# Moving VectorE's add of the attention output rows ahead of the FFN's normalisation and gated products

**Profiler page.** The page is one execution under the profiler, slowest core; times in us unless marked ns, Lnnn a source line. Parts: engine busy times, 40 slices in busy tenths (PEclk is TensorE's granted clock), DMA queues, the critical chain, the costliest instruction groups (busy, mean ns, idle before and its releaser), DMA issues.

```text
span 1976.3 us, 37984 instructions
## 1 busy us (share of the span) xinstructions
PE 1629.2 (82%) x13323; PEld 1165.4 (59%) x13323; DVE 1227.3 (62%) x3746; ACT 1069.7 (54%) x2751; POOL 906.9 (46%) x668
## 2 busy tenths in 40 slices
PE   5999996899989966889887788999976675958777
PEld 5999994566666643334544466666654554636655
DVE  3555555777777734555763787766654985636565
ACT  3565654688777724556543578777762112314332
POOL 1333334676666511233443776666622674432035
PEclk9999998899999986899876899999998896968989
DMA  5000000111111100000000111111100001210012
GB/s 203 1 1 1 1 1 9 29 31 27 26 26 25 26 6 0 1 1 1 1 1 1 23 32 27 26 26 26 26 20 0 0 0 33 25 30 1 1 43 22
DMA packets 41082, 38.64 MB, mean 20 GB/s; under 512 B 21944, under 2 KB 32192, under 8 KB 40512
## 3 DMA queue, kind: packets, MB, share of 16 engines
q1 hardware_dynamic: 35264, 32.02, 6.2%
q0 software_dynamic: 5632, 4.20, 1.7%
HBM read 13.14 MB, written 4.20 MB: 9 GB/s over the span
## 4 chain that ended last, share of the span: by engine, by line
PE 37%; DVE 17%; issue 14%; ACT 10%; POOL 7%; POOLq 0%; DMA 0%; DVEq 0%; ACTq 0%; SPq 0%
PE ps L682 4%; ACT arena L977 3%; PE ps L328 3%; PE ps L502 3%; PE ps L483 3%; PE ps L492 2%; PE ps L695 2%; PE ps L598 2%; ACT arena L1114 2%; PE ps L495 2%; PE ps L900 2%; PE ps L908 2%; PE ps L586 2%; DVE arena L1618 2%; POOL arena L2263 1%
## 5 line engine op out<-in xcount | busy, mean ns | idle before, releaser
L977 ACT ACTIVATE arena<-ps 128x512 f32<-128x512 f32 (+4 forms) x670 | 357.2, 589 | 309.5 <-PE ps L328 106.8
L1214 ACT ACTIVATE arena<-ps 128x320 f32<-128x320 f32 (+4 forms) x256 | 132.5, 561 | 137.4 <-PE ps L682 134.5
L1610 DVE CUSTOM_DVE_ANT_0 arena<-ps,consts,g_ss 128x128 f32<-128x128 f32 x512 | 145.6, 347 | 97.3 <-PE ps L483 96.8
L1114 ACT ACTIVATE arena<-arena,g_small 128x128 f32<-128x128 f32 x512 | 198.7, 406 | 0.5
L2192 POOL TENSOR_TENSOR arena<-arena,consts 128x512 f32<-128x512 f32 (+1 forms) x64 | 93.5, 1462 | 195.8 <-ACT arena L1214 195.7
L2213 POOL TENSOR_TENSOR arena<-arena 128x512 f32<-128x512 f32 x64 | 81.8, 1278 | 193.3 <-DVE arena L1618 193.3
L682 PE MATMUL ps<-arena 32*128 32x160 f32 (+4 forms) x1024 | 122.3, 468 | 20.8 <-ACT arena L1214 10.2
L328 PE MATMUL ps<-consts,arena 128*128 128x128 f32 x400 | 80.7, 340 | 70.6 <-POOL arena L2171 19.8
L1617 DVE TENSOR_TENSOR arena<-ps,tabs 128x512 f32<-128x512 f32 x128 | 87.8, 686 | 53.4 <-ACT arena L1083 45.8
L502 PE MATMUL ps<-weights,arena 128*128 128x512 f32 x128 | 78.6, 699 | 51.0 <-DVE Y L1633 51.0
L328 PEld LDWEIGHTS ps<-consts,arena 128*128 128x128 f32 x400 | 57.1, 173 | 105.4 <-POOL arena L2171 24.6
(11 more groups left out here) (256 smaller groups left out, 4176.7 us busy)
## 6 DMA issues: line engine op xcount, KB each, us to landing
arena<-arena SPq DMA_DIRECT2D x112, 128.0 KB, 2.3
weights<-in_w SPq DMA_DIRECT2D x1, 5069.0 KB, 24.3
weights<-in_w SPq DMA_DIRECT2D x1, 2052.0 KB, 12.7
arena<-Y SPq DMA_DIRECT2D x64, 32.0 KB
arena<-Y SPq DMA_DIRECT2D x64, 31.8 KB
consts<-in_c SPq DMA_DIRECT2D x1, 1278.0 KB, 8.9
sorted_rows<-X SPq DMA_DIRECT2D x1, 1024.0 KB, 5.1
X<-sorted_rows SPq DMA_DIRECT2D x4, 256.0 KB, 3.8
```

The source lines that it names most:

```text
L977: copy = lambda o, i: act.activation(o, i, ACT.Copy)
L1114: last = act.activation(g_p[:, n % 2, 4 * hf + i, :], g_sc[:, 4 * hf + i, :], ACT.Exp, scale=-1.0, bias=g_mn[:, h:h + 1], accum_out=g_rs[: ...
L1214: act.activation(b_p[:, U % 2, 2 * gp:2 * gp + 2, at:at + n], ps[:, b:b + 2, 0:n], ACT.Exp, scale=float(HD) ** -0.5).then_inc(s.b_exp, 1)
L1610: last = dve.tensor_tensor_reduce(g_sc[:, 4 * hf + i, :], ps[:, 4 + hf, i * P:(i + 1) * P], C("mask_f" if n % NT else "mask_f0"), g_ss[:, ...
```

**Timings so far.**

| What | Value |
|---|---|
| time, median of 3 runs | 1979.46 us (1974.05 to 1980.69) |
| time of the profiled execution | 1978.14 us |
| its span in the trace | 1976.3 us |
| PE busy | 1629.2 us, 82% |
| DVE busy | 1227.3 us, 62% |
| ACT busy | 1069.7 us, 54% |
| POOL busy | 906.9 us, 46% |
| PE's share of the chain that ended last | 37% (DVE 17%, issue 14%, ACT 10%) |

**Task.**

```python
h = shift_token(x)
q, k, v = split(h @ wqkv)              # 8 heads of 64
q, k = rotary(l2norm(q) * qs, l2norm(k) * ks)
o = local_attention(q, k, v)           # windows of 64 rows, each sees itself and the one before
x = x + o @ wo                         # the output rows; this addition is what moves
h = layernorm(shift_token(x)) @ w1 + b1
a, g = split(h)
x = x + (a * gelu(g)) @ w2 + b2
```

**Patch.** In VectorE's loop over the steps, `add_out(t - 2)` stood behind the gated products, ahead of `norm_out`. Now it has one of three places: in steps of lag 10 ahead of `sums`, in steps of lag 12 (and not 10) behind `add_down`, in all others directly behind `sums`. Each step still has one such add.

```diff
                     if live(t + 2):
                         rope_q(t + 2)
+                    if live(t - 2) and at_step(t, 10):
+                        add_out(t - 2)
+                    if live(t + 2):
                         sums(t + 2)
+                    if live(t - 2) and not at_step(t, 10) and not at_step(t, 12):
+                        add_out(t - 2)
                     if at_step(t, 7):
                         need(dve, gs.hnt, m0 + group)
                         norm_apply(1, g_hn, g_h, gs.h2)
...
                     if at_step(t, 12):
                         add_down((t - 12) // 4)
+                    if live(t - 2) and at_step(t, 12) and not at_step(t, 10):
+                        add_out(t - 2)
                     for lag, half, c in FFN_STEPS:
                         if half == 1 and at_step(t, lag):
                             mid((t - lag) // 4, c)
-                    if live(t - 2):
-                        add_out(t - 2)
                     if live(t - 1):
                         dve.wait_ge(gs.dve_step, stepped.n)
                         norm_out(t - 1)
```

**After the run.** Faster: a run takes 1.7% less time than it did.

| | before | after |
|---|---|---|
| time, median | 1979.71 us (1974.05 to 1980.69, 4 runs) | 1943.32 us (1939.72 to 1950.96, 4 runs) |
| ratio | | 0.9827, 95% interval 0.9811 to 0.9843 |
| time and span of the profiled execution | 1978.14 and 1976.3 us | 1945.41 and 1943.6 us |
| PE busy | 1629.2 us, 82% | 1622.5 us, 83% |
| DVE busy | 1227.3 us, 62% | 1223.0 us, 63% |

The account below looks back on a forecast made before the run. TensorE was taken to set the pace in both windowed-attention stages, waiting for VectorE; 10 x 1.75 + 12 x 1.4 is 34 us, clock may add 6, other waits take some back: 1944 us, from 1928 to 1962.

Parts of the forecast that it names:

- The step of lag 10, with the first two gated products: Windowed-attention steps with the first two gated products: earlier add lets projection and scores start sooner, about 1.75 us each, ten steps.
- The clock: Scores behind the projection in steps of the first two gated products: shorter idle may hold it, up to 0.6 us each.
- The step of lags 7 and 11, behind that one: Next step: add runs when normalisation began, projection soon after, scores about 1.4 us sooner, in twelve steps.
- the rest: Steps without FFN work and the other stages: predicted to stay as they were.
- the way in which the prediction said that the time could end slower: Add waiting for output rows holds up sums, GpSimd's roots pace the next step: 0.5 us in 22 steps, 1990 us.

**Why the prediction was nearly right in sum, and where a step of it was not.**

**What caused the gain.** The change freed TensorE from waiting ahead of the projection of the values, and thereby also held its clock. The wait for the add fell from 51.0 to 12.1 us; of these 38.9 us, 14.3 came back as a wait of the scores for the gated products. By the lengths of the steps, 24.2 us of the gain is less waiting and 11.3 us is clock, and one step near the end of each stage took back 1.7 us in all. With the add early but the projection held back until the gated products and the normalised rows were done, the kernel took 1974.83 us against 1976.89: of the gain 2 us were left, 5 at most, so it is TensorE's wait at the projection that matters. The forecast was 1944 us, the time 1943.32; that the two are so close is in part luck, since two steps of the forecast missed in opposite directions.

In the rows below L502 is the projection of the values, L483 the scores, L1633 the add, L561 the output rows and L1654 the gated products.

**The step of lag 10, with the first two gated products: mis-sized.** The prediction gave ten such steps 1.75 us each, 17.5 us, read from one step. In that step the projection took 2.08 and the scores 1.72 us, at the lower clock. In three of the ten both ran at full clock, as in this one of the kernel before:

```profile
629.92 1.10 PE L483 MATMUL ps<-arena 64*64 64x128 f32 x32
...
641.23 1.12 PE L502 MATMUL ps<-weights,arena 128*128 128x512 f32 x2 [1.96 <-DVE Y L1633]
642.29 1.10 PE L483 MATMUL ps<-arena 64*64 64x128 f32 x32
```

The idle time is the same, 1.96 us. At full clock such a step, from its scores to the next, took 12.36 us before (12.37 in this one) and 11.53 after, so moving the add gives it 0.83 us: the wait of 1.95 us less the 1.12 us for which the scores now wait for the gated products. Ten steps make 8.3 us, not 17.5. About 0.95 us of the 1.75 was the projection's low clock, which the prediction counted with the wait.

**The clock: more than its own term.** The prediction set "up to 0.6 us" on the scores for the clock, 6 us in all, and held it uncertain. With the wait filled by useless transposes, and nothing else changed, the kernel took 1961.94 us, 15 to 17 us less, and the steps that the wait touches became 11.3 us shorter. TensorE's granted clock over 200 us of the first stage rose from 0.97 to 1.00 with it, as with the change. This and the step above offset each other: 17.5 us, or 23.5 with the uncertain 6, was forecast for both, and 8.3 + 11.3 = 19.6 measured. In the trace of the kernel before, the low clock met seven of the ten steps. The scores behind the projection took 0.62 to 0.89 us over their 1.10 there, 5.7 us in all, near the 6 of that term; the projections took 3.4 us more than at full clock, not the 9.2 us that the 17.5 held; the 2.2 us that are left fell on other matmuls, for which the prediction had no term. The Trainium skill, in "TensorE: Matmul & The Clock Gate", Part 1, says that a gate passes a share of the clock's pulses by how busy TensorE has been of late, and that the lower level is the default. The traces agree: work that nobody reads took the low clock away, and the time with it.

**The step of lags 7 and 11, behind that one: as forecast.** Twelve steps at 1.4 us were to give 16.8 us. At full clock a step of lag 11 took 11.42 us before and 10.02 after, 1.40; the first of lag 7 in each stage, which has no gated product, gave 0.97 (10.77 to 9.80). Ten of the first and two of the second make 15.9 us.

**A step not foreseen.** The prediction counted the steps that have both a projection and FFN work, and gave the rest nothing. In step 30 of each stage there are gated products but no projection left, so the early add helps nobody, and VectorE stands for the output rows ahead of the gated products. The kernel before:

```profile
680.32 1.61 DVE L1654 SCALAR_TENSOR_TENSOR arena<-ps,weights,arena 128x512 f32<-128x512 f32 x2 [1.18 <-ACT arena L1150]
682.89 0.29 DVE L1633 TENSOR_TENSOR Y<-Y,ps 128x128 f32<-128x128 f32 x1 [0.96 <-PE ps L561]
...
683.87 1.10 PE L483 MATMUL ps<-arena 64*64 64x128 f32 x32
```

and after:

```profile
664.61 0.29 DVE L1633 TENSOR_TENSOR Y<-Y,ps 128x128 f32<-128x128 f32 x1 [3.86 <-PE ps L561]
...
664.93 1.36 DVE L1654 SCALAR_TENSOR_TENSOR arena<-ps,weights,arena 128x512 f32<-128x512 f32 x2
...
666.43 1.10 PE L483 MATMUL ps<-arena 64*64 64x128 f32 x32 [0.78 <-DVE arena L1654]
```

VectorE waits 3.86 us for the output rows, the products come behind, and the scores wait 0.78 us for them. The step grew from 8.27 to 9.12 us, 1.7 us in both stages. This is close to the way in which the prediction said that the time could end slower, an add that waits for the output rows and holds up what stands behind it. The prediction expected it at the sums, with GpSimd's roots pacing the next step; in the 22 steps no wait of VectorE's for these roots shows, and it came true here only, at the gated products. The Trainium skill ("Trainium Architecture — The Big Picture", section "Inside one NeuronCore") says that each engine has an instruction stream of its own and that they meet only at semaphores; the 3.86 us here agree: the add waits at its semaphore, and the products behind it in VectorE's stream wait with it.

**The sum.** 8.3 + 15.9 + 11.3 - 1.7 is 33.8 us; measured were about 34 (31 to 37). The placements overlap in the clock: moving the adds of lag 10 alone gave 21 us and moving the others alone 22, together 43.

**What stays open.** Why the same idle time of 1.95 us lowered the clock in some steps and not in others was not settled. Nor was it settled why the kernel with the projection held back came out 3 us under the 1978 us expected at least, nor where the adds of lag 10 alone gained some 5 us outside the steps of the sum.

**What to carry to other kernels.**

An in-order engine that shares a buffer with another should do the small operation that frees the buffer before the long ones that nobody waits for yet; but look behind that wait, since the next one, here the scores' for the gated products, takes part of the gain. Before one step's rows are multiplied by the number of steps, read the same rows in several steps: a duration at the low clock belongs to a term of its own. And check the ends of the pipeline, where the one that was waiting has already gone.

**What the runs showed of the hardware.**

An idle time of TensorE of 1.95 us cost more than itself in some steps: in one the projection and the scores behind it took 2.08 and 1.72 us instead of 1.13 and 1.10, and in three of the ten steps with the same idle time neither took longer. Filling it with 16 transposes, and the wait of the steps of lag 7 with 12, whose results nobody reads, made the kernel 0.84% faster (0.9916, 0.9897 to 0.9934) though within the step the projection came no earlier behind the values (3.10 us after their start, against 3.11). With the waits of lag 10 kept and the others removed, the ten steps of lag 11 kept the full clock in all but two (10.03 to 10.04 us, and 11.44 and 11.45 in those two).
